# A two-layer feed-forward kernel: transposes of layer 0 moved to TensorE, column sums divided anew, first tiles loaded by halves

**Profile.** How to read it: one execution, slowest core, us unless ns; L and a number is a source line. 1 busy time by engine, 2 the same in 40 slices (tenths; PEclk the granted TensorE clock), 3 DMA queues, 4 the chain that set the end, 5 groups by cost and what they waited for, 6 DMA issues and landing times.

```text
span 330.5 us, 5442 instructions; the slowest of 8 cores (319.7 to 330.5 us)
## 1 busy us (share of the span) xinstructions
PE 295.6 (89%) x1651; PEld 283.1 (86%) x1651; DVE 187.8 (57%) x520; ACT 68.3 (21%) x150; POOL 131.3 (40%) x187
## 2 busy tenths in 40 slices
PE   8875996985997989898994889999999999999996
PEld 8765994974986989788993879999999999999995
DVE  0669923582279587754563185737464564657352
ACT  3536031320131232221364020000101010101000
POOL 2049999604744476725280068303030302020020
PEclk9795799899699999999998699999999999999999
DMA  5999219038505512962008912938190919230303
GB/s 115 321 317 289 104 53 294 15 71 211 200 0 191 201 65 71 198 199 71 0 2 164 240 58 76 189 95 167 63 201 8 229 27 229 35 129 0 127 5 125
DMA packets 30604, 42.59 MB, mean 129 GB/s; under 512 B 10536, under 2 KB 20592, under 8 KB 30576
## 3 DMA queue, kind: packets, MB, share of 16 engines
q1 hardware_dynamic: 30432, 42.10, 48.1%
q10 hardware_dynamic: 144, 0.15, 0.1%
HBM read 33.85 MB, written 8.39 MB: 128 GB/s over the span
## 4 chain that ended last, share of the span: by engine, by line
PE 56%; DVE 11%; POOL 11%; DMA 8%; issue 8%; SPq 2%; ACT 1%; DVEq 1%; POOLq 0%; ACTq 0%
PE psB L1114 37%; PE psT L1092 9%; PE psB L1142 6%; DMA mixbuf<-in_mixw 4%; POOL Wlo L437 4%; DVE HT L950 3%; PE psB L1073 3%; POOL conv_x L487 2%; DMA res<-in_x 2%; DMA conv_x<-x_scratch 2%; PE psT L1114 2%; POOL res L448 1%; DVE outb L823 1%; DVE part_lo L741 1%; POOL mixbuf L469 1%
## 5 line engine op out<-in xcount | busy, mean ns | idle before, releaser
L1114 PE MATMUL psB<-Whi,Yhi 128*128 128x384 f32 (+2 forms) x320 | 90.8, 349 | 6.2 <-POOL Ylo L510 4.3
L448 POOL TENSOR_TENSOR res<-res,bias 128x256 f32<-128x256 f32 x64 | 45.6, 742 | 111.2 <-DMA res<-x_scratch 91.1
L1114 PE MATMUL psB<-Wlo,Yhi 128*128 128x384 f32 (+2 forms) x320 | 88.6, 342 | 0.0
L1114 PE MATMUL psB<-Whi,Ylo 128*128 128x384 f32 (+2 forms) x320 | 88.2, 341 | 0.0
L1114 PEld LDWEIGHTS psB<-Whi,Yhi 128*128 128x128 f32 x320 | 58.7, 192 | 8.3 <-issue 7.1
L1114 PEld LDWEIGHTS psB<-Wlo,Yhi 128*128 128x128 f32 x320 | 59.5, 190 | 0.3
L1114 PEld LDWEIGHTS psB<-Whi,Ylo 128*128 128x128 f32 x320 | 59.5, 190 | 0.0
L1092 PE MATMUL psT<-taps,conv_x 128*128 128x128 f32 x256 | 33.0, 284 | 5.7 <-DMA conv_x<-x_scratch 5.7
L1092 PEld LDWEIGHTS psT<-taps,conv_x 128*128 128x128 f32 x256 | 32.5, 200 | 6.0 <-issue 6.0
L437 POOL TENSOR_TENSOR Wlo<-stage,Whi 128x290 fp32r<-128x290 f32 (+1 forms) x24 | 25.4, 1090 | 26.9 <-DVE weighted_low L939 20.4
L823 DVE TENSOR_TENSOR outb<-psB,res 128x512 f32<-128x512 f32 (+1 forms) x31 | 19.5, 669 | 20.4 <-PE psB L1142 20.1
(11 more groups left out here) (146 smaller groups left out, 384.7 us busy)
## 6 DMA issues: line engine op xcount, KB each, us to landing
stage<-in_l0w SPq DMA_DIRECT2D x8, 580.5 KB, 13.1
stage<-in_l1w SPq DMA_DIRECT2D x8, 580.0 KB, 7.6
res<-in_x SPq DMA_DIRECT2D x8, 512.0 KB, 6.4
x_scratch<-outb SPq DMA_DIRECT2D x8, 512.0 KB, 3.4
conv_x<-x_scratch SPq DMA_DIRECT2D x16, 256.0 KB, 6.6
res<-x_scratch SPq DMA_DIRECT2D x8, 512.0 KB, 5.2
conv_x<-x_scratch SPq DMA_DIRECT2D x16, 254.0 KB, 7.7
out<-outb SPq DMA_DIRECT2D x7, 512.0 KB, 3.0
```

The costliest lines, as they stand in the source:

```text
L448: last = pool.tensor_tensor(res[:, par, piece], res[:, par, piece], bias[:, piece], ALU.add)
L1114: last = mm(bank(n, b)[:, 0:cols], y, w[:, k, BANK0[b]:BANK0[b] + cols], start=(k == 0 and y is yh and w is Whi), stop=ends)
```

**Timings so far.**

| what | us or share |
|---|---|
| time before, median of 3 runs | 332.86 (331.07 to 334.43) |
| the profiled execution's own time | 332.01 |
| its span, slowest core (core 3) | 330.5 |
| spans of the eight cores | 319.7 to 330.5 |
| granted TensorE clock, mean, core 3 / core 1 | 0.953 / 0.983 |
| TensorE busy (matmul) | 295.6 (89%) |
| VectorE / GpSimd / ScalarE busy | 187.8 (57%) / 131.3 (40%) / 68.3 (21%) |
| matmul of 384 columns, mean, three passes | 0.349, 0.342, 0.341 |
| VectorE's addition of 512 columns from PSUM (line 782), mean | 0.690 |
| VectorE's 32x32 transposes (line 950), 144 of them, mean | 0.202 |
| TensorE's waits for VectorE's low part of a product (line 1073 behind 741), 8 of them | 7.6 in total, longest 1.7 |

**Reference program.**

```python
# layer 0
att   = softmax(mlp(cond_128) + b2)                       # 8 mixing modes
agg_w = einsum('bk,koi->boi', att, weight)                # 64 x 64 per batch entry
y     = einsum('boi,bih->boh', agg_w, x) + (att @ bias_k)[:, :, None]
base  = y @ W_base.T + b_base
gates = softmax(y @ W_gate.T); thr = sigmoid(y @ W_thr.T + b_thr) / 8
w     = relu(gates - thr); w = w / sum(w)
h     = y @ A.T                                           # 8 experts x rank 16
x     = x + base + 2 * einsum(h, w, B)
# layer 1: y = grouped convolution of x + row terms; x = x + base(y) + top-2 experts(y)
```

**Patch.**

- All eight transposes of layer 0 go to TensorE (`TURNED_ON_PE`); before, tiles 3, 4 and 5 were transposed on VectorE in 16 squares each.
- The sums over the weights' rows: VectorE now takes 768 columns of each chunk and GpSimd 256 (before 512 each). The 138 gate columns are summed by one reduction over all eight chunks. Apart from the first addition, VectorE's additions stand among the steps of tiles 0 to 2, and the spread of the sums stands within tile 2, into a PSUM bank of tile 0.
- Tiles 0 and 1 of x are loaded by halves, both first halves ahead of the third weight chunk, and TensorE takes the first four chunks of both tiles first. The mixing matrix of tile 0 is placed behind the weights' splits on ScalarE and VectorE.
- The low parts of x tiles 2 and 3 are made on VectorE instead of GpSimd; GpSimd makes the mixing matrix ahead of the low part of x from tile 4 on.
- `rank_one` comes later in tiles 0 to 6 and, for tile 7, ahead of the convolution's evacuation (before it came behind `emit` of tile 6). TensorE's third column group waits only for `add_rest` of two tiles before, not for its whole `emit`.

```diff
 CHUNK_ORDER = {n: (0, 1, 2) if n == 2 else (2, 0, 1) for n in range(8)}
-TURNED_ON_PE = (0, 1, 2, 6, 7, 14, 15)
+TURNED_ON_PE = (0, 1, 2, 3, 4, 5, 6, 7, 14, 15)
+SUMMED = 3 * CH
 LOW_W = ((0, 1, 3, 4, 6, 7), (0, 2, 4, 6))
...
             sp.dma_start(conds[:, 0:ends[3]], condw[:, 0:ends[3]]).then_inc(cond_in, 16)
-            sp.dma_start(xt_tile(0)[:, 0:HB], xt[0:P, 0:HB]).then_inc(first_half_in, 16)
+            sp.dma_start(xt_tile(0)[:, 0:HB], xt[0:P, 0:HB]).then_inc(first_half_in[0], 16)
             load_w(range(0, 2))
-            sp.dma_start(xt_tile(0)[:, HB:H], xt[0:P, HB:H]).then_inc(x_loaded[0], 16)
-            load_xt(1)
+            sp.dma_start(xt_tile(1)[:, 0:HB], xt[P:2 * P, 0:HB]).then_inc(first_half_in[1], 16)
             load_w(range(2, 4))
+            for n in range(2):
+                sp.dma_start(xt_tile(n)[:, HB:H], xt[n * P:(n + 1) * P, HB:H]).then_inc(x_loaded[n], 16)
             sp.dma_start(mixT, mixw).then_inc(mix_in, 16)
...
             sp.dma_start(rows, crow).then_inc(cond_out, 16)
-            sp.wait_ge(yhi_half, 2)
-            sp.wait_ge(ylo_half, 2)
+            sp.wait_ge(yhi_half, 3)
+            sp.wait_ge(ylo_half, 3)
             load_xt(2)
...
                 so_far = stage[:, 0, :] if k == 1 else sums
-                for piece in (slice(HB, HB + CH), slice(HB + CH, H)):
-                    last = pool.tensor_tensor(sums[:, piece], so_far[:, piece], stage[:, k, piece], ALU.add)
-                last.then_inc(w_summed_pool, 1)
+                pool.tensor_tensor(sums[:, SUMMED:H], so_far[:, SUMMED:H], stage[:, k, SUMMED:H], ALU.add)\
+                    .then_inc(w_summed_pool, 1)
+            split_lo(2, 0)
             mixing_matrix(0)
-            add_chunk(1)
-            split_lo(2, 0)
-            add_chunk(2)
-            add_chunk(3)
             split_lo(5, 0)
-            for k in range(4, KT):
-                add_chunk(k)
             pool.wait_ge(up_hi, 1)
             low_up(0, range(PIECES))
+            residual(0, 0)
+            for k in range(1, KT):
+                add_chunk(k)
             mixing_matrix(1)
-            residual(0, 0)
...
                     split_lo(1, 1)
-                if lay1 == 0 and n:
-                    split_y(n + 1, range(2))
                 if n == 1:
...
                     mixing_matrix(n + 1)
+                    if n > 2:
+                        split_y(n + 1, range(2))
                     residual(n + 1, 0)
...
                     act.wait_ge(sums_spread, 2 + h)
-                    last = nc.scalar.copy(col_sums[:, h * HB:(h + 1) * HB], psT[:, h, :])
-                last.then_inc(col_sums_copied, 1)
+                    nc.scalar.copy(col_sums[:, h * HB:(h + 1) * HB], psB[:, 2, :]).then_inc(col_sums_copied, 1)
...
             split_w(1, 0)
-            split_x(0, 1)
             split_x(1, 0)
             split_w(2, 0)
+            split_w(3, 0)
+            split_x(0, 1)
             split_x(1, 1)
-            split_w(3, 0)
-            place_m(0)
             for k in range(4, KT):
                 split_w(k, 0)
+            place_m(0)
             act.wait_ge(b0_in, 16)
...
                     high_part(0, 1)
-                    copy_sums()
                     high_ht(0, 0)
...
                     high_part(2, 0)
+                    copy_sums()
                     place_m(2)
...
                     dve.wait_ge(w_in[0], 16)
-                    dve.wait_ge(consts, 3)
                 else:
                     dve.wait_ge(w_summed, k - 1)
-                so_far, gates_so_far = (stage[:, 0, 0:HB], stage[:, 0, H:NW]) if k == 1 else (sums[:, 0:HB], gate_sums[:, :])
-                nc.vector.tensor_tensor(sums[:, 0:HB], so_far, stage[:, k, 0:HB], ALU.add)
-                nc.vector.tensor_tensor(gate_sums[:, :], gates_so_far, stage[:, k, H:NW], ALU.add).then_inc(w_summed, 1)
+                so_far = stage[:, 0, :] if k == 1 else sums
+                nc.vector.tensor_tensor(sums[:, 0:SUMMED], so_far[:, 0:SUMMED], stage[:, k, 0:SUMMED], ALU.add)\
+                    .then_inc(w_summed, 1)
...
                 dve.wait_ge(res_ready, n + 1)
-                dve.wait_ge(col_sums_copied, 1)
+                if n < 3:
+                    dve.wait_ge(rest_added, n + 1)
+                dve.wait_ge(col_sums_copied, 2)
                 dve.wait_ge(row_bias_ready, 1)
...
                 dve.wait_ge(res_ready, n + 1)
-                if n < STEPS:
+                if n >= 3 and n < STEPS:
                     dve.wait_ge(ranked, n + 1)
...
                 dve.wait_ge(rest_added, n + 1)
+                if n < STEPS:
+                    dve.wait_ge(ranked, n + 1)
                 if j:
...
             split_w(0, 0)
+            split_y(1, 0)
             split_w(1, 0)
-            split_y(0, 1)
-            split_y(1, 0)
-            add_chunk(1)
+            dve.wait_ge(att_copied, 1)
+            nc.vector.tensor_tensor(biased_att, attb[:, :, :], bcast(mode_bias, 1, STEPS), ALU.mult).then_inc(biased, 1)
             split_w(3, 0)
-            split_y(1, 1)
-            add_chunk(2)
-            add_chunk(3)
-            split_w(4, 0)
-            place_m(0)
-            nc.vector.tensor_tensor(biased_att, attb[:, :, :], bcast(mode_bias, 1, STEPS), ALU.mult).then_inc(biased, 1)
-            add_chunk(4)
-            split_w(6, 0)
-            add_chunk(5)
             dve.wait_ge(biased, 1)
             nc.vector.tensor_reduce(row_bias[:, :], biased_att, AX.X, ALU.add).then_inc(row_bias_ready, 1)
+            split_y(0, 1)
+            split_w(4, 0)
+            split_y(1, 1)
+            split_w(6, 0)
+            dve.wait_ge(consts, 3)
+            for k in range(KT):
+                dve.wait_ge(w_in[k], 16)
+            nc.vector.tensor_reduce(gate_sums[:, :], stage[:, :, H:NW].rearrange("p k n -> p n k"), AX.X, ALU.add)\
+                .then_inc(gates_summed, 1)
             split_w(7, 0)
-            add_chunk(6)
-            add_chunk(7)
+            place_m(0)
+            add_chunk(1)
             dve.wait_ge(sums_spread, 1)
...
                     low_part(0, 0)
+                    split_y(2, 0)
+                    split_y(2, 1)
                     weigh(0, 0)
                     low_part(0, 1)
+                    add_chunk(2)
+                    low_ht(0, 0)
+                    add_rest(0)
+                    add_chunk(3)
                 elif n == 2:
-                    low_ht(0, 0)
                     place_m(1)
...
                     low_part(1, 0)
-                    rank_one(0)
+                    add_chunk(4)
+                    add_chunk(5)
                     weigh(1, 0)
                     low_part(1, 1)
-                    add_rest(0)
-                    emit(0, 0)
+                    split_y(3, 0)
+                    add_chunk(6)
                     low_part(2, 0)
+                    add_chunk(7)
+                    split_y(3, 1)
                     place_m(2)
                     low_ht(1, 0)
-                    rank_one(1)
+                    rank_one(0)
+                    emit(0, 0)
                     low_part(2, 1)
                     add_rest(1)
+                    rank_one(1)
                     emit(1, 0)
...
                     low_ht(2, 0)
-                    rank_one(2)
                     add_rest(2)
...
                     low_part(3, 0)
+                    rank_one(2)
                     emit(2, 0)
-                    turn_squares(3)
+                    rank_one(3)
                 elif lay1 == 0:
...
                     low_ht(n - 1, 0)
-                    rank_one(n - 1)
                     place_m(n)
                     add_rest(n - 1)
+                    low_part(n, 2)
                     emit(n - 1, 0)
-                    low_part(n, 2)
                     weigh(n, 0)
                     low_part(n, 0)
-                    if pe_turns(n, 0) is None:
-                        turn_squares(n)
+                    rank_one(n)
                 elif n == STEPS - 1:
...
                     low_ht(n - 1, 0)
-                    rank_one(n - 1)
                     place_m(n)
+                    rank_one(n)
                     evacuate_conv(n + 1, 0)
...
                     emit(n - 1, 0)
-                    rank_one(n)
                     for h in range(2):
...
                     pe.wait_ge(ylo_half, 2 * n + 1 + 2 * k // KT)
-                if k == 0 and j != 0 and not (n == 2 and 2 not in banks):
+                if k == 0 and n >= STEPS:
                     pe.wait_ge(emitted, n - 1)
+                elif k == 0 and n > 2:
+                    if 2 in banks:
+                        pe.wait_ge(rest_added, n - 1)
+                    if 0 in banks:
+                        pe.wait_ge(emitted, n - 1)
+                elif k == 0 and banks == (2,):
+                    pe.wait_ge(col_sums_copied, 2)
                 if n == STEPS:
...
                     high(0, 1)
+                    high(1, 0)
```

(68 more changed lines are left out.)

**Estimate beforehand.** TensorE was taken as the bound, losing time to waits and slow clock up to about 186 us. Terms -12 + 5 - 7 - 4 - 6 = -24 us gave 309 us, between 300 and 320.

**Effect.** New time over old: 0.9537, so faster.

The changed kernel takes 317.24 us (median of 4 runs, 316.43 to 318.0) against 332.5 us (331.07 to 334.43). The ratio is 0.9537, with a 95% interval from 0.9482 to 0.9592. In the profiled execution (317.14 us) the eight cores span 311.6 to 315.6 us, before 319.7 to 330.5. The ratios leave out executions in which the cores of a die showed a lower clock and a longer span; the times beside them are medians of all executions of a kernel.

A forecast was written before the change was run, and what follows sets the result against it.

The forecast's parts named there:

- the term some 9 us earlier: Tile 8: TensorE waits for a convolution load issued after tile 7's rank-one term; that term coming earlier gains 6 us.
- The start: Load of tiles 0 and 1, up to tile 2: 4 us of idle, 5 of slow clock, 3.02 before tile 2; minus 12.
- the first reason given: Tiles 0 and 1: ScalarE stood 4.93 us at the first mixing matrix, weight splits queued behind; TensorE then idled 3.19 us.
- The step that failed: tiles 2 and 3: Tile 2 loses 5 us to the sums; tile 3 gains 7 us.
- The term of 5 us: Tile 2: six additions of 768 columns at 1.0 us each, two spreads and copies partly delay TensorE; plus 5.
- the 7 us of gain: Tile 3: no 4.35 us wait behind a GpSimd low part, nor about 2.5 us of slow clock after; minus 7.
- Transposes on TensorE: Tiles 3 to 5: sixteen transposes of 0.202 us leave VectorE, and waits for the product's low part shrink; minus 4.
- the other side: Tiles 1 to 3: VectorE becomes the bound, second layer's weight loads delay the residual; tile 2 costs 25 us extra; slower 0.04.
- The 337 us: Whole kernel's time if VectorE became the bound in tiles 1 to 3; about 337 us, chance of slower 0.04.

**Why the prediction was right in direction and range, and too large in its gain.**

The kernel was forecast at 309 us from 332.9, and takes 317.24 against 332.5: 15 us faster instead of 24.

**What the 15 us are made of.** By stages of TensorE on the slowest cores, the kernel gained 13.4 us up to tile 2's start, 2.5 us from tile 3's last mixing to tile 6's, and 7.3 us at the wait for the second convolution's load; tiles 2 and 3 took 7.8 us back, and the end is half a microsecond longer.

**The main cause that a run shows by itself** is the last of these gains: the rank-one term of tile 7 stands earlier in VectorE's list, so the second convolution's load is issued 7.7 us earlier (3.4 us behind tile 6's last mixing instead of 11.1, on all cores) and TensorE hardly stands for it any more. With that term alone put back, the kernel took 328.73 us, ratio 0.9883: 11.5 of the 15 us were gone. The start's gain is larger, but more than half of it was lost again in tiles 2 and 3, and no run took it away by itself. The prediction had the term some 9 us earlier and priced it at 6 us, from TensorE's idle time on one core. The mechanism was right and the term somewhat too small. All eight cores wait 3.7 to 8.2 us with the term put back, and the convolution after the wait runs 3.75 us instead of 2.02; the stage took 8.0 us longer on the median core and 10.0 us on the slowest, which sets the time.

**The start was right in size, not in its first reason.** 12 us were forecast for tiles 0 and 1: 7 us of idle time and 5 us of slow clock. Tile 2 starts 13.4 us earlier on the slowest cores and 13.9 us on the median ones. TensorE's idle time up to there fell from 10.1 to 1.6 us, its mean granted clock rose from 0.92 to 1.00, and 1.3 us are the spread of the sums, which only moved into tile 2. But the first reason given, ScalarE's wait for the first mixing matrix ahead of the weight splits, is worth nothing by itself: with only that order changed in the old kernel the time stayed (ratio 1.0016), and TensorE's wait moved to GpSimd's low part of a weight chunk, 6.38 us. With GpSimd's first low part and tile 2's moved too, three column sums on GpSimd (7.1 us) held the next low part, and tile 2 started 2.2 us earlier. The prediction also named the sums and the two tiles' work per chunk; that the rest of the gain comes from these, and from the loads by halves, is argued and not shown.

**The step that failed: tiles 2 and 3.** The prediction let tile 2 lose 5 us to the sums, with their spreads, and the start of tile 3 gain 7 us, 2 us of gain in all. Measured from tile 2's first matmul to tile 3's last mixing, the stretch grew by 7.8 us on the slowest cores and by 12.4 us on the median core. That took back most of the start's gain. Three things stand behind it:

- What was put into tile 2. The term of 5 us was too small: up to its own first mixing the tile grew from 19.7 to 29.0 us on the median core. With VectorE's sums of the weights' columns cut from 768 columns to 8, it took 25.0 us and the kernel 313.17 us, so the sums cost 4 us of the 9.3 or a little more (tile 2 took 29.0 to 30.7 us in the kernels that make the sums in full, 25.0 and 25.2 in the two that don't). The trace divides the rest only in part. The spreads of the sums take 1.3 us there with narrow sums and were moved in from ahead of the tile; idle time is still 5.3 us instead of 1.6, in waits for the mixing matrix of tile 1 and for the chain of small VectorE steps that makes the gate weights of tiles 0 and 1. Which cause sets these waits stays open, as making that matrix earlier only moved them.
- The order behind the residuals. Tile 0's output did not come earlier with its tile: it was written at 70.7 us against 69.3 before, since the rank-one term waits for sums that are now spread inside tile 2. The residual of tile 2 is loaded behind that output, and GpSimd stood 23.55 us for it. The change had taken the low part of tile 3's x from behind this residual, as the prediction says; tile 3's mixing matrix still stood there, and the prediction did not look at it. So TensorE waited 3.3 to 5.3 us in tile 3 on the eight cores, and on the slowest worked at a granted clock of 0.50 for 4.8 us after it. Moving that matrix alone only moved the wait to the next item of the list, the low part of tile 4, where it was 6.92 us. That item stood behind the residual of tile 3, and this one's load behind SyncE's issues of the convolution's weights (76.7 to 84.9 us), while the output that it also followed was done at 77.3 us. With the matrix, this low part and tile 3's rank-one term moved, the stretch from tile 2's own first mixing to tile 3's last shrank from 28.0 to 22.5 us.
- The wait that the 7 us of gain were read from. 4.35 us at tile 3's start was the slowest core's; the seven others waited 0 to 2.1 us there. The row was read rightly for its core, but on the other cores there was little to win.

With the sums cut (760 of 768 columns are left out of six additions, so the time shows a price), the three items moved and tile 1's mixing matrix made before GpSimd's sums, the stretch from tile 2's first matmul to tile 3's last mixing fell from 57.3 to 47.5 us (44.9 before) and the time to 308.11 us, which is where the prediction had put the changed kernel. So about 9 us of the forecast gain went into these orders and sums. That tile 1's matrix has a share in this isn't shown, since tile 2 was no shorter with it than with the narrow sums.

**Transposes on TensorE.** 4 us were forecast for tiles 3 to 6 and the waits for low parts of the product. From tile 3's last mixing to tile 6's the gain is 2.5 us; the transposes were not put back apart, so what each part of the change has in this is argued only. The end of the kernel, forecast as unchanged, took 142.9 us against 142.4.

**Slower, as the other side had it.** The prediction's case for a slower kernel was that the sums hold VectorE and push the second layer's weight loads into the residual's load. These loads do wait for the last sum (issued at 63.0 us, before at 46.4), but tile 2's residual took no longer for it: 7.6 us from its issue to its use in both kernels. Tile 2 did grow, but by about 9 us and not by 25. The 337 us that the prediction gave for this case don't follow from its terms: 25 us more than its sum are 334 us.

**What to carry to other kernels.**

A head start lasts only as far as the next thing that does not move with it. Before adding up gains, follow the loop that feeds back (here: output, store, residual load, and what stands in line behind the residual) and ask whether its first event comes earlier too. In an engine's ordered list, nothing that TensorE needs soon should stand behind work that waits for a transfer; and when one such item is moved, look at the next. The same holds for the list that issues the transfers: here a store and a residual load stood behind 8 us of other issues. A wait that was read on the slowest core should be looked up on the others before it is priced.

**What the runs showed of the hardware.**

The same VectorE addition of 768 columns of two SBUF operands took 0.94 and 0.95 us while GpSimd stood idle, and 1.06 us, 1.26 us and 2.85 us for two (1.4 us each) while it made mixing matrices. GpSimd's steps grew too: the first two GpSimd rows, steps of 256 and 128 columns, stand beside the pair of additions, the last two, the same steps, beside an idle VectorE. All are from the changed kernel's core 4:

```profile
45.36 1.06 DVE L752 TENSOR_TENSOR conv_x<-conv_x,stage 128x768 f32<-128x768 f32 x1
...
46.87 1.26 DVE L752 TENSOR_TENSOR conv_x<-conv_x,stage 128x768 f32<-128x768 f32 x1
...
52.93 2.85 DVE L752 TENSOR_TENSOR conv_x<-conv_x,stage 128x768 f32<-128x768 f32 x2
...
60.60 0.95 DVE L752 TENSOR_TENSOR conv_x<-conv_x,stage 128x768 f32<-128x768 f32 x1
...
61.94 0.94 DVE L752 TENSOR_TENSOR conv_x<-conv_x,stage 128x768 f32<-128x768 f32 x1
```

```profile
53.70 1.28 POOL L475 TENSOR_TENSOR mixbuf<-mixbuf 128x256 f32<-128x256 f32 x1
55.11 0.99 POOL L477 TENSOR_TENSOR mixbuf<-mixbuf 128x128 f32<-128x128 f32 x1
...
84.11 0.72 POOL L475 TENSOR_TENSOR mixbuf<-mixbuf 128x256 f32<-128x256 f32 x1
84.97 0.45 POOL L477 TENSOR_TENSOR mixbuf<-mixbuf 128x128 f32<-128x128 f32 x1
```

The Trainium skill's page "SBUF — State Buffer", in the section "SBUF: two separate sides", says that a VectorE instruction with two SBUF inputs and a GpSimd instruction that reads SBUF exclude each other on a shared port pair, each for the other's whole length. The trace agrees in direction: with GpSimd at work the additions are a tenth to a half longer, and GpSimd's two steps took 1.28 and 0.99 us beside them instead of 0.72 and 0.45. So the price of a sum depends on what GpSimd does beside it.
